# Rotary self-attention: the half swap moves from permutation products to VectorE

## What was changed

The permutation matrix `rot` and the products with it are gone. VectorE now writes the swapped and multiplied halves itself: one operation reads partitions 64 to 127 of the query or key in SBUF and writes partitions 0 to 63 of `turned`, another goes the other way, and the two full-height operations that were there follow. `turned` has two buffers. The projections of a group are spread as two, two, two and none over the four units, and the rotations of that group as none, two, two and one; a unit's first rotation comes ahead of its division, a second one behind it.

```diff
         if rotary:
-            rot, cs, turned = sb("rot", [P, P]), sb("cos_sin", [P, 2, TOK]), sb("rotated", [P, TOK])
+            cs, turned = sb("cos_sin", [P, 2, TOK]), sb("rotated", [P, 2, TOK])
...
         if rotary:
-            load(0, rot[:, :], A["c_rot128"])
             load(0, cs[:, :, :], A["c_cs128"])
...
             if n < 0:
-                each = ("k0 q0 q1 rk q2 r0 q3 r1 v0 r2 r3" if rotary else "q0 k0 q1 k1 q2 k2 q3 k3 v0 v1 v2 v3").split()
+                each = ("k0 q0 q1 q2 q3 v0" if rotary else "q0 k0 q1 k1 q2 k2 q3 k3 v0 v1 v2 v3").split()
...
-            each = ("k0 q0 q1", "q2 rk r0", "q3 r1 r2 v0", "r3")[j].split() if rotary else (f"q{j}", f"k{j}", f"v{j}")
+            each = ("k0 q0", "q1 q2", "q3 v0", "")[j].split() if rotary else (f"q{j}", f"k{j}", f"v{j}")
             return [(x[0], g, x[1:]) for x in each]
 
+        def turns_of(n):
+
+            if not rotary or n >= UNITS or n // 4 + 1 >= GROUPS:
+                return []
+            each = "k0 q0 q1 q2 q3" if n < 0 else ("", "k0 q0", "q1 q2", "q3")[n % 4]
+            return [(x[0], 0 if n < 0 else n // 4 + 1, x[1:]) for x in each.split()]
+
         order = [x for n in range(-1, UNITS) for x in tasks(n)]
+        rotations = [x for n in range(-1, UNITS) for x in turns_of(n)]
         index = {x: c for c, x in enumerate(order)}
-        taker = [x[0] == "r" or (x[0] == "v" and not rotary) for x in order]
+        taker = [x[0] == "v" and not rotary for x in order]
...
-                    elif what == "r":
-                        source = ("k", g, "0") if j == "k" else ("q", g, j)
-                        pe.wait_ge(S["act_took"], rank[index[source]])
-                        x = KT[:, g % 2, 0, :] if j == "k" else QT[:, g % 2, int(j), :]
-                        last = nc.tensor.matmul(bank, rot[:, :], x, start=True, stop=True)
...
-                    y = KT[:, g % 2, 0, :] if j == "k" else QT[:, g % 2, int(j), :]
-                    if rank[c] > 1:
-                        dve.wait_ge(S["rotated"], rank[c] - 1)
-                    nc.vector.tensor_tensor(turned[:, :], M.bank[c % 2], cs[:, 1, :], ALU.mult).then_inc(S["dve_took"], 1)
+                def rotate(x):
+                    what, g, j = x
+                    y = KT[:, g % 2, 0, :] if what == "k" else QT[:, g % 2, int(j), :]
+                    r = rotations.index(x)
+                    swapped = turned[:, r % 2, :]
+                    dve.wait_ge(S["act_took"], rank[index[x]])
+                    if r >= 2:
+                        dve.wait_ge(S["rotated"], r - 1)
+                    step(nc.vector.scalar_tensor_tensor(swapped[0:SEQ, :], y[SEQ:P, :], -1.0, cs[0:SEQ, 1, :], ALU.mult, ALU.mult))
+                    step(nc.vector.tensor_tensor(swapped[SEQ:P, :], y[0:SEQ, :], cs[SEQ:P, 1, :], ALU.mult))
                     step(nc.vector.tensor_tensor(y, y, cs[:, 0, :], ALU.mult))
-                    dve.wait_ge(S["dve_took"], rank[c])
-                    nc.vector.tensor_tensor(y, y, turned[:, :], ALU.add).then_inc(S["rotated"], 1)
+                    nc.vector.tensor_tensor(y, y, swapped, ALU.add).then_inc(S["rotated"], 1)
...
                         for x in tasks(n):
                             take(x)
+                        for x in turns_of(n):
+                            rotate(x)
                         continue
...
                     for x in tasks(n)[0:2]:
                         take(x)
+                    for x in turns_of(n)[0:1]:
+                        rotate(x)
                     if n < UNITS:
                         divide(n)
                     for x in tasks(n)[2:]:
                         take(x)
+                    for x in turns_of(n)[1:]:
+                        rotate(x)
                     if n >= 3:
                         add(n - 3)
```

More of the change, by code:

```diff
@@ L1455, in take @@
                     dve.wait_ge(S["projected"], c + 1)
[L1456 to L1462, removed]
-                    y = KT[:, g % 2, 0, :] if j == "k" else QT[:, g % 2, int(j), :]
-                    if rank[c] > 1:
-                        dve.wait_ge(S["rotated"], rank[c] - 1)
-                    nc.vector.tensor_tensor(turned[:, :], M.bank[c % 2], cs[:, 1, :], ALU.mult).then_inc(S["dve_took"], 1)
+                    t = int(j)
+                    if g >= 2:
+                        dve.wait_ge(S["o_ready"], 4 * (g - 2) + t + 1)
+                    nc.vector.tensor_tensor(V[:, g % 2, t, :], M.bank[c % 2], v_bias[:, g * BANK:(g + 1) * BANK],
+                                            ALU.add).then_inc(S["dve_took"], 1)
+                def rotate(x):
[8 more added lines that the diff above has]
+                    step(nc.vector.tensor_tensor(swapped[SEQ:P, :], y[0:SEQ, :], cs[SEQ:P, 1, :], ALU.mult))
                     step(nc.vector.tensor_tensor(y, y, cs[:, 0, :], ALU.mult))
-                    dve.wait_ge(S["dve_took"], rank[c])
-                    nc.vector.tensor_tensor(y, y, turned[:, :], ALU.add).then_inc(S["rotated"], 1)
+                    nc.vector.tensor_tensor(y, y, swapped, ALU.add).then_inc(S["rotated"], 1)
                 def shift(u):
```

## What the kernel has to compute

```python
def _rope(x):                      # x[..., L, D], D = 128
    even, odd = jnp.split(x, 2, axis=-1)
    r_even = even * cos - odd * sin
    r_odd = even * sin + odd * cos
    return jnp.concatenate([r_even, r_odd], axis=-1)

q = jnp.einsum('bim,ghmd->bghid', x, w_aq)
k = jnp.einsum('bim,gmd->bgid', x, w_ak)
v = jnp.einsum('bim,gmd->bgid', x, w_av)
q, k = _rope(q), _rope(k)
s = jnp.einsum('bghid,bgjd->bghij', q * qk_mult, k * qk_mult)
s = s - INF_APPROX * mask          # causal
p = jax.nn.softmax(s, axis=-1)
o = jnp.einsum('bghij,bgjd->bghid', p, v)
r = jnp.einsum('bghid,ghdm->bim', o, w_ao)
```

## Baseline

| what | before |
| --- | --- |
| median of 3 runs | 3398.93 us |
| the profiled execution | 3399.84 us (its span 3398.1 us) |
| TensorE matmul busy | 2928.2 us (86%) |
| VectorE busy | 2306.3 us (68%) |
| ScalarE busy | 1661.5 us (49%) |
| mean granted TensorE clock | 0.926 |
| VectorE in one unit, apart from rotations: mask add, maximum, its scaling, reciprocal, division, residual add | 687, 686, 170, 173, 692, 416 ns |
| scores of the first unit | from 955.09 us |
| last rotation on VectorE | from 1041.5 us |

### Profiler output for the unedited kernel

One profiled execution on the slowest core, in us unless ns is written; L12 is line 12 of the kernel. 1 busy time (PEld: TensorE's weight loads), 2 busy tenths in 40 slices (PEclk: granted clock), 3 DMA queues, 4 the chain that ended last, 5 costly groups with the idle time before them and its releaser, 6 DMA issues. The chain is left out here.

```text
span 3398.1 us, 34475 instructions
## 1 busy us (share of the span) xinstructions
PE 2928.2 (86%) x10306; PEld 1460.1 (43%) x10306; DVE 2306.3 (68%) x3705; ACT 1661.5 (49%) x3370; POOL 1177.2 (35%) x992
## 2 busy tenths in 40 slices
PE   7999999999798989999961349898967799999897
PEld 3344444443456654444440123333334344444564
DVE  4688888888265536888737657888876378885243
ACT  2555555555243225666620137676742166665243
POOL 0023333335200003666615004666761046665002
PEclk9999999999999989999985669999978799999998
DMA  2100000000060011110010100000000210100301
GB/s 109 38 0 20 20 20 20 20 0 11 18 177 1 1 71 41 40 40 30 1 64 12 40 10 20 11 11 11 1 18 29 84 51 30 40 30 1 115 1 44
DMA packets 73482, 110.50 MB, mean 33 GB/s; under 512 B 15792, under 2 KB 61776, under 8 KB 71888
## 3 DMA queue, kind: packets, MB, share of 16 engines
q1 hardware_dynamic: 73296, 108.29, 9.9%
HBM read 107.23 MB, written 1.05 MB: 32 GB/s over the span
## 5 line engine op out<-in xcount | busy, mean ns | idle before, releaser
L814 POOL TENSOR_TENSOR acc<-acc,probs 128x512 f32<-128x512 f32 (+2 forms) x768 | 982.3, 1279 | 739.9 <-ACT probs L635 708.5
L532 PE MATMUL psum<-probs,ctx_rows 128*128 128x512 f32 (+1 forms) x1248 | 634.1, 594 | 16.6 <-ACT probs L635 6.8
L515 PE MATMUL psum<-QT,ctxT 128*128 128x512 f32 (+1 forms) x1248 | 634.0, 594 | 3.2 <-PEq L56 1.9
L716 DVE TENSOR_TENSOR probs<-probs,psum 128x512 f32<-128x512 f32 (+2 forms) x832 | 557.7, 675 | 10.4 <-PE psum L556 10.1
L659 ACT COPY probs<-psum 128x512 f32<-128x512 f32 (+2 forms) x624 | 364.7, 585 | 275.4 <-PE psum L515 271.1
L470 PE MATMUL psum<-wk_sb,ctxT 128*128 128x512 f32 (+1 forms) x832 | 388.9, 595 | 11.9 <-ACT ksq L586 10.7
L532 PEld LDWEIGHTS psum<-probs,ctx_rows 128*128 128x128 f32 (+1 forms) x1248 | 234.1, 190 | 320.6 <-issue 283.7
L740 DVE SCALAR_TENSOR_TENSOR top<-psum,hidden,top 128x512 f32<-128x512 f32 (+1 forms) x384 | 287.5, 749 | 121.8 <-ACT probs L659 118.9
L586 ACT ACTIVATE ksq<-psum 128x1024 f32<-128x1024 f32 (+1 forms) x208 | 212.7, 1023 | 281.9 <-PE psum L470 281.0
L811 POOL COPY acc<-probs 128x512 f32<-128x512 f32 x64 | 39.5, 618 | 839.3 <-ACT probs L635 839.3
L635 ACT ACTIVATE probs<-probs,hidden 128x512 f32<-128x512 f32 (+1 forms) x416 | 299.0, 723 | 56.6 <-DVE probs L716 54.6
(11 more groups left out here) (440 smaller groups left out, 3888.7 us busy)
## 6 DMA issues: line engine op xcount, KB each, us to landing
ctx_rows<-in_ctx_rows SPq DMA_DIRECT2D x24, 832.0 KB, 4.6
ctxT<-in_ctx_T SPq DMA_DIRECT2D x24, 800.5 KB, 4.9
ctxT<-in_ctx_T SPq DMA_DIRECT2D x8, 792.5 KB, 4.3
wq_sb<-in_L_xattn_Wq SPq DMA_DIRECT2D x3, 2048.0 KB, 7.6
wo_sb<-in_L_xattn_Wo SPq DMA_DIRECT2D x3, 2048.0 KB, 9.9
wd<-in_L_ffn_wd SPq DMA_DIRECT2D x1, 3072.0 KB, 12.0
w_q<-in_L_attn_w_aq SPq DMA_DIRECT2D x8, 256.0 KB, 3.2
w_o<-in_L_attn_w_ao SPq DMA_DIRECT2D x1, 2048.0 KB, 10.4
```

The costliest lines, as they stand in the source:

```text
L515: nc.tensor.matmul(M.bank[i % BANKS][0:m, :], key, M.QT[:, s, HG * (g % U):HG * (g % U + 1), :], start=True, stop=True).then_inc(S["scored ...
L532: last = nc.tensor.matmul(M.bank[V_BANKS[g % len(V_BANKS)]], rows[0:m, s % 2, t, :], probs[0:m, j % RING, :], start=t == 0, stop=t == NT - 1)
L716: nc.vector.tensor_tensor(x, x, M.bank[M_BANKS[g % len(M_BANKS)]][0:m, :], ALU.subtract).then_inc(S["shifted"], 1)
L814: nc.gpsimd.tensor_tensor(a, a, x, ALU.add).then_inc(S["summed"], 1)
```

## Expected

TensorE bounded the stage before; with the change, VectorE's 23 us chain plus a 7.4 us first unit gives 30.4 us a group against 30.8. Net about 1 or 2 us gained, or near 3404 if the clock falls: 3400 us, 3392 to 3408.

## Timing with the edit

About level: a run takes 0.17% more time than it did.

The kernel takes 3402.64 us (median of 18 runs, 3397.84 to 3405.98) against 3397.27 us for the kernel before in the same series (18 runs): a ratio of 1.0017, 95% interval 1.0011 to 1.0024. It is slower by 5.4 us, less than the executions of one kernel spread (3393.35 to 3402.52 for the kernel before), but outside the interval of the ratio.

The account below looks back on a forecast made before the run.

Parts of the forecast that it names:

- TensorE's saving, 4.3 us a group: In each group of four units, five products of two passes go, and TensorE's work falls to about 26.5 us.
- The price of a rotation, 2.9 us against 2.1: On VectorE, four dependent operations replace three; a half-height one costs 0.69 us like a full one, 0.03 us between steps.
- The group's period, 30.4 us: First unit some 7.4 us, then VectorE's chain of 23 us to the next group's scores: 30.4 against 30.8 before.
- about 3 us of idle time ahead of it: Ahead of each group, TensorE's gain becomes idle time of about 3 us while scores wait for the last rotation.
- The fill: Before the first scores: ends about 1.5 us earlier, with five rotations taking 14.5 us from the first copy.
- The first group, a loss of about 1 us: The stage's first group loses about 1 us, since it was short.
- the way to a slower end: After new idle time at three boundaries TensorE's clock falls, 2 us each, ending near 3404 us; slower had chance 0.23.
- The likeliest case of 3400 us: Whole kernel: 3400 us predicted, 3392 to 3408; within 0.2% had chance 0.62.
- a gain of 1 or 2 us: Whole kernel: net of the terms, about 1 or 2 us gained, unless the clock falls.
- the case in which the clock falls: New idle time slows TensorE at three boundaries, 2 us each, and the kernel ends near 3404 us.

## Review

### Why the prediction was right and where it was off

Below, a unit is one group and one tile of 128 tokens, a group is four units, a join is a unit's product with the output weights, and the stage runs from the first scores to the start of the last two joins.

**The main cause.** TensorE was relieved of the permutation products as foretold. But each rotation grew from three operations on VectorE to four, the rotations ended in a group's last unit, and the next group's scores waited for them: VectorE, not TensorE, set the pace. With the two half-height operations made one (which leaves the swap out) and the rest of the change kept, the kernel took 0.9964 of the time of before in place of 1.0017, and the stage 102.5 us in place of 116.4 (110.0 before). That one operation, 20 times, is the difference between a gain of 0.36% and a loss of 0.17%. Where the four operations stand matters too: with all of them kept and the rotations only moved one unit earlier, the stage took 108.2 us, 8.3 of the 13.9 us between those two, and the kernel 0.9996 of the time of before.

**TensorE's saving, 4.3 us a group: right.** With three operations to a rotation the groups that TensorE filled fell from 30.4 to 27.0 us, with 0.8 us of waiting in them, so that about 26.3 us of work were left against the 26.5 foretold.

**The price of a rotation, 2.9 us against 2.1: right.** The groups of instructions in the trace after (operation, tile, size, count, busy us, mean ns, idle before) read

```profile
L1475 DVE TENSOR_TENSOR QT<-QT,rotated 128x512 f32<-128x512 f32 x16 | 11.1, 692 | 0.5
...
L1473 DVE TENSOR_TENSOR rotated<-QT,cos_sin 64x512 f32<-64x512 f32 x16 | 11.0, 689 | 0.6
L1472 DVE SCALAR_TENSOR_TENSOR rotated<-QT,cos_sin 64x512 f32<-64x512 f32 x16 | 10.9, 684 | 0.5
```

so that an operation on 64 partitions costs what one on 128 does (684 and 689 ns against 692), and the last rotation of a group takes from 1010.08 to 1012.93 us, 2.85 us. The Trainium skill, in "VectorE: DVE Perf Modes", the section on the trn2 errata, gives a float32 tensor_tensor of 512 elements a partition 691 ns, and counts no partitions; the trace agrees.

**The group's period, 30.4 us, and about 3 us of idle time ahead of it: right.** It was added up from a first unit of 7.4 us and a chain on VectorE of 23 us from the second unit's scores to the next group's. The second group, whose products ran at a granted clock of 1.00, measured 7.42 and 22.61, together 30.03 us, and the waits ahead of the next groups were 3.76 and 3.71 us; the forecast's own terms, 30.4 less 26.5 us of TensorE's work, give 3.9 and not 3. The period of before was given as 30.8 us, but the starts of the groups' scores lie 30.4 us apart: both periods were put 0.4 us too long, so the difference came out right by luck. That VectorE's chain sets the period is shown by two runs: moving one projection ahead of the chain lengthened that group by 1.72 us, a projection's time, and starting the rotations a unit earlier cut it to 26.04 us.

**The fill (the projections and rotations ahead of the first unit), 1.5 us earlier: right.** From the first key product to the first scores it took 19.14 us in place of 20.74. The other 0.45 us of the 2.05 by which the first scores came earlier lies ahead of it, in a wait for a load (2.38 us in place of 2.85); that wait varies from 2.28 to 2.72 us between the runs that have the change.

**The first group, a loss of about 1 us: mis-sized; it lost 3.5 us.** The prediction noted that this group was short, and put no more on it than that. But in its first three units there are no joins yet, TensorE has less to do, and VectorE already bound this group before. The timeline of VectorE before shows one wait for a permutation product ahead of the first rotation, and from there on work without a gap up to the last rotation; the next group's scores start 0.10 us behind its end, at 981.54 us:

```profile
963.23 0.18 DVE L1492 RECIPROCAL row_sum<-row_sum 128x4 f32<-128x4 f32 x1 [4.96 <-ACT scores L1412]
...
967.04 0.69 DVE L1466 TENSOR_TENSOR rotated<-psum,cos_sin 128x512 f32<-128x512 f32 x1 [1.38 <-PE psum L1302]
...
969.17 0.69 DVE L1493 TENSOR_TENSOR scores<-scores,row_sum 128x512 f32<-128x512 f32 x1
969.78 0.68 DVE L1466 TENSOR_TENSOR rotated<-psum,cos_sin 128x512 f32<-128x512 f32 x1
970.38 0.68 DVE L1467 TENSOR_TENSOR QT<-QT,cos_sin 128x512 f32<-128x512 f32 x1
971.10 0.69 DVE L1469 TENSOR_TENSOR QT<-QT,rotated 128x512 f32<-128x512 f32 x1
971.71 0.68 DVE L1478 TENSOR_TENSOR scores<-psum,mask_table 128x512 f32<-128x512 f32 x1
...
980.75 0.69 DVE L1469 TENSOR_TENSOR QT<-QT,rotated 128x512 f32<-128x512 f32 x1
```

With the change the same stretch of VectorE is

```profile
961.33 0.18 DVE L1498 RECIPROCAL row_sum<-row_sum 128x4 f32<-128x4 f32 x1 [4.59 <-ACT scores L1414]
...
982.21 0.69 DVE L1475 TENSOR_TENSOR QT<-QT,rotated 128x512 f32<-128x512 f32 x1
```

without a gap from end to end. It grew from 18.21 us (963.23 to 981.44) to 21.57 (961.33 to 982.90), and 3.4 of the 3.5 us lie there. Where an engine works without gaps, everything added lands on the path: the five rotations, longer by some 0.95 us each, cost 4.7 us, and only the 1.4 us of waiting for the first product, which is gone, came off.

**The clock: priced as the way to a slower end, at 2 us on each of three boundaries; it came, on two.** Behind the waits of 3.76 and 3.71 us the granted clock was 0.74 and 0.70, that is, part of the unit ran at 1.2 GHz and the rest at 2.4. With TensorE kept busy through the waits, which stayed, the unit behind the first took 7.43 us in place of 9.97 and the last units 22.86 in place of 23.91: 3.6 us in all. In the first group the clock had fallen too: behind a wait of 3.93 us in its last unit the granted clock was 0.55 (975.6 to 981.3 us). But there VectorE, which worked on without a gap, set the pace, and the next group's scores ran at full speed. The Trainium skill, in "TensorE: Matmul & The Clock Gate", the section on oscillation in real kernels, tells of a kernel whose TensorE waits for data between bursts of products, is throttled at every wait and pays the way back to full speed each time; the trace agrees, with 2.55 us behind one wait and 1.05 behind the other. The likeliest case of 3400 us held only a part of this cost.

**The sum.** The fill gave 2.05 us; the first group cost 3.5, the second gave 0.4, the third cost 2.2 (2.55 by the clock, less 0.4) and the last units 1.15 (1.05 by the clock): +4.4 us in the two profiled executions, of 4.6 us between their spans and 5.4 us between the medians. Without the clock the forecast was a gain of 1 or 2 us; without the 3.6 us of the clock the profiled executions show a loss of 0.8, and the 2.5 us that the first group cost beyond its term are the difference. The forecast of 3400 us was 1 us above the 3398.93 us that were then known, a value between that gain and the 3404 us that it gave for the case in which the clock falls, and the measured step is 5.4 us, nearer to that case. That the kernel still lies 2.6 us from the forecast is in part luck, since the kernel before measured 1.7 us less in the longer series.

**Spreading the projections helped.** With the projections left as before, the half swap made the stage 4.8 us longer still (121.2 us) in the profiled execution; the kernel's time, 1.0025 of before (1.0014 to 1.0036) against 1.0017, does not separate the two.

### What to carry to other kernels

Before work is moved from a busy engine to one that is idle a third of the time, add up the receiving engine's chain between the points where the two wait for each other: here it was 22.6 us of a 30 us period, and one more operation of 0.7 us to each rotation turned TensorE's saving into waiting. A half-height operation on VectorE was no cheaper here than a full one (684 to 689 ns against 692), so splitting by partitions doubled the price. And a wait on TensorE can cost more than its length: behind one of 3.76 us the next unit took 9.97 us in place of 7.43, at a granted clock of 0.74. Removing the wait by starting the dependent work earlier gave back 8.3 us of the stage here, while filling it with products that nothing reads gave back only the clock's share, 3.6 us, of which 1.5 were lost again in the first group.

### What the runs showed of the hardware that was not expected

- An operation of VectorE that reads the other 64 partitions lasts no longer for it: 684 and 689 ns for 64 x 512 from one half of the partitions to the other, with the second operand in the half it writes, against 692 ns for the plain 128 x 512 operations. But it started later: with the change 0.72 us behind the start of the division ahead of it (966.78 to 967.50), where with three operations to a rotation the full-height one in the same place, behind the same waits in the code, started 0.60 us behind (963.79 to 964.39). Whether the change of partitions or the other kind of operation does that was not tested.
- Two operations of VectorE with no wait between them start closer than their length: 969.78 to 970.38, 0.60 us apart at 0.68 us each, in the kernel before; with a wait on the operation before it is 0.72 us (970.38 to 971.10). So a rotation took 1.93 us to the start of the next operation before (969.78 to 971.71) and takes 2.77 us with the change (1010.08 to the reciprocal at 1012.85): 0.84 us more, and not only the 0.69 us of one operation. With the later start of the first operation it is some 0.95 us.
